# Expert stage: hidden rows transposed before the next unit's inputs; path stage: exit codes made on TensorE

## What was changed

In the path stage the instruction of `exits` goes. Its sum (STEP times the code, plus steps of 2j) is made on TensorE by two bf16 products of 256 columns that accumulate in bank 4 or 5, and `spread` reads its second operand from that bank. The order of VectorE's instructions is new. In the expert stage the hidden rows' transposes are a function of their own, which stands before the next unit's input transposes; ScalarE's copies are swapped in the same way.

```diff
-        steps_2j = carve(P)
+        steps_2j = carve(2, P, dt=BF16)
+        step_ident = carve(P, dt=BF16)
...
-                pool.tensor_scalar(steps_2j, iota_2j[:, :], STEP, None, ALU.mult).then_inc(edge_made, 1)
+                pool.memset(steps_2j[:, :, :], 0.0).then_inc(edge_made, 1)
+                pool.wait_ge(edge_made, 4)
+                pool.tensor_scalar(steps_2j[0:1, :, :], iota_2j[0:1, :].unsqueeze(1).to_broadcast([1, 2, P]), STEP, None,
+                                   ALU.mult).then_inc(edge_made, 1)
+                pool.tensor_scalar(step_ident, ident[:, :], STEP, None, ALU.mult).then_inc(edge_made, 1)
...
             @block.tensor
             def _(pe):
+                pe.wait_ge(edge_made, 9)
+                for m in range(PAIRS):
+                    exits = ps[4 + m % 2][:, 0:2 * P]
+                    pe.wait_ge(up_done, m + 1)
+                    if m > 1:
+                        pe.wait_ge(scan_done, m - 1)
+                    pe.matmul(exits, step_ident, code[:, m % 2, :], start=True, stop=False)
+                    pe.matmul(exits, ones_bf[:, :], steps_2j.rearrange("p i j -> p (i j)"), start=False, stop=True)\
+                      .then_inc(code_psum, 1)
...
                 def ups(m):
                     if m > 1:
-                        dve.wait_ge(scan_done, m - 1)
+                        dve.wait_ge(code_psum, m - 1)
...
-                def exits(m):
-
-                    own = code[:, m % 2, :].rearrange("p (i j) -> p i j", i=2)
-                    dve.wait_ge(up_done, m + 1)
-                    dve.scalar_tensor_tensor(own, own, STEP, steps_2j.unsqueeze(1).to_broadcast([P, 2, P]),
-                                             ALU.mult, ALU.add).then_inc(code_done, 1)
-
                 def spread(m):
...
-                    dve.wait_ge(code_done, m + 1)
-                    dve.tensor_tensor_scan(upper_flat[:, at], upper_flat[:, at], code[:, m % 2, :],
+                    dve.wait_ge(code_psum, m + 1)
+                    dve.tensor_tensor_scan(upper_flat[:, at], upper_flat[:, at], ps[4 + m % 2][:, 0:2 * P],
                                            0.0, ALU.add, ALU.min).then_inc(scan_done, 1)
 
                 for m in range(PAIRS):
                     above(2 * m)
                     if m:
-                        stops(m - 1)
+                        ups(m - 1)
                     along(2 * m)
                     if m:
-                        ups(m - 1)
+                        stops(m - 1)
                     above(2 * m + 1)
                     if m:
-                        exits(m - 1)
+                        spread(m - 1)
                     along(2 * m + 1)
-                    if m:
-                        spread(m - 1)
                 last = PAIRS - 1
+                ups(last)
                 stops(last)
-                ups(last)
...
-                def down(m, j):
-
-                    e = table(pe, mybir.EngineType.PE, tile_expert, m)
+                def transpose_hidden(m, j):
+
                     for u in range(U):
                         pe.wait_ge(act_ready, m * U + (u + 1))
...
                         ins.then_inc(ht_psum, 1)
+
+                def down(m, j):
+
+                    e = table(pe, mybir.EngineType.PE, tile_expert, m)
                     for u in range(U):
                         pe.wait_ge(ht_ready, m * U + (u + 1))
...
                     up(m)
+                    if not (isinstance(m, int) and m < 1):
+                        transpose_hidden(m - 1, 1 - j)
                     if not (isinstance(m, int) and m == NU - 1):
                         transpose_in(m + 1, 1 - j, before + j)
                     if not (isinstance(m, int) and m < 1):
                         down(m - 1, 1 - j)
                 transpose_in(0, 0, 0)
                 units(pe, unit)
+                transpose_hidden(NU - 1, (NU - 1) % 2)
                 down(NU - 1, (NU - 1) % 2)
...
                 def unit(m, j, before):
+                    if not (isinstance(m, int) and m < 1):
+                        hidden(m - 1)
                     if not (isinstance(m, int) and m == NU - 1):
                         inputs(m + 1)
-                    if not (isinstance(m, int) and m < 1):
-                        hidden(m - 1)
```

More of the change, by code:

```diff
@@ L868, in decoder_layer @@
         upper_done, row_done = sem("upper_done"), sem("row_done")
-        stop_done, up_done, code_done, scan_done = sem("stop_done"), sem("up_done"), sem("code_done"), sem("scan_done")
+        stop_done, up_done, code_psum, scan_done = sem("stop_done"), sem("up_done"), sem("code_psum"), sem("scan_done")
         far_psum, middle_step = sem("far_psum"), sem("middle_step")
@@ L922, in _ @@
                                 ident[0:HALF, 0:HALF].unsqueeze(1).to_broadcast([HALF, 2, HALF])).then_inc(fold_made, 1)
-                dve.wait_ge(edge_made, 7)
+                dve.wait_ge(edge_made, 9)
                 def above(i):
@@ L998, in _ @@
                 step(dve.tensor_tensor(lowest, own_row, one_back, ALU.min))
-                exits(last)
                 step(dve.tensor_tensor(from_above, own_row, one_back, ALU.is_lt))
```

## What the kernel has to compute

```python
def _dtw_cost(D):                       # R[i,j] = D[i,j] + min(R[i-1,j], R[i,j-1], R[i-1,j-1])
    ...
def _backtrack(R, T1, T2):              # from the last corner, the cheapest of the three predecessors
    ...
def _L0_ffn_ref(x, gate_w, w1, b1, ln1_g, ln1_b, w2, b2, ln_g, ln_b):
    ...
    h = jnp.einsum('td,edh->teh', xf, w1) + b1
    h = _ln(h, ln1_g, ln1_b)
    h = jax.nn.gelu(h, approximate=False)
    y = jnp.einsum('teh,ehd->ted', h, w2) + b2
    ...
x = x + _L0_attn_ref(_layernorm(x, axis=-1), ...)
x = x + _L0_xattn_ref(ctx_1024, _layernorm(x, axis=-1))
x = x + _L0_ffn_ref(_layernorm(x, axis=-1), ...)
```

## Where the time went without the edit

| | |
|---|---|
| median of 3 runs | 1670.76 us (1670.68 to 1673.7) |
| profiled execution: its time, its span | 1673.24 us, 1671.4 us |
| busy in the span: PE, DVE, ACT, POOL | 71%, 74%, 41%, 38% |
| 1000 to 1200 us (expert stage): PE, DVE, ACT busy | 192.47, 155.51, 86.55 us |
| same stretch: granted TensorE clock | 1.00 |
| 650 to 700 us (path stage): PE, DVE busy | 1.27, 48.56 us |
| same stretch: granted TensorE clock | 0.50 |

### Profiler output for the unedited kernel

How to read it: one execution, slowest core, us unless ns; L and a number is a source line. 1 busy time by engine, 2 the same in 40 slices (tenths; PEclk the granted TensorE clock), 3 DMA queues, 4 the chain that set the end, 5 groups by cost and what they waited for, 6 DMA issues and landing times. The chain is left out here.

```text
span 1671.4 us, 26229 instructions
## 1 busy us (share of the span) xinstructions
PE 1183.0 (71%) x6392; PEld 933.7 (56%) x6393; DVE 1241.0 (74%) x3225; ACT 689.7 (41%) x1768; POOL 635.5 (38%) x578
## 2 busy tenths in 40 slices
PE   5589898898998710025664399999999999999000
PEld 4578787787787610024554166667666676666000
DVE  4788878888877549976785377778777787776486
ACT  2266555664665410014443044444444444444132
POOL 4252341531523100003777333333433334334596
PEclk9799999999999765556665699999999999999555
DMA  2304034042141226526763312111121111210595
GB/s 86 101 1 139 30 108 138 0 138 86 52 138 58 82 72 244 173 96 236 253 230 115 99 50 65 52 62 60 60 66 53 61 60 58 66 49 34 206 350 204
DMA packets 130368, 176.78 MB, mean 106 GB/s; under 512 B 11660, under 2 KB 109712, under 8 KB 128016
## 3 DMA queue, kind: packets, MB, share of 16 engines
q1 hardware_dynamic: 117648, 142.53, 26.7%
q0 software_dynamic: 12672, 33.71, 5.4%
HBM read 114.05 MB, written 63.19 MB: 106 GB/s over the span
## 5 line engine op out<-in xcount | busy, mean ns | idle before, releaser
L1550 PE MATMUL bank<-arena 128*128 x1088 | 241.1, 380 | 0.5 <-ACT arena L1578 0.5
L1531 PE MATMUL bank<-arena 128*128 x544 | 240.2, 594 | 0.1
L1550 PEld LDWEIGHTS bank<-arena 128*128 128x128 f32 x1088 | 204.6, 191 | 27.2 <-issue 0.7
L1486 POOL DMA_INDIRECT pair_out_scratch<-arena x136 | 138.0, 1015 | 198.5 <-ACT arena L1585 164.7
L1622 DVE TENSOR_TENSOR arena<-bank,arena 128x512 f32<-128x512 f32 x136 | 94.0, 691 | 142.8 <-PE bank L1531 142.8
L1531 PEld LDWEIGHTS bank<-arena 128*128 128x128 f32 x544 | 103.6, 191 | 116.8 <-issue 115.1
L1184 POOL DMA_INDIRECT slots_scratch<-arena x128 | 123.8, 967 | 78.8 <-issue 72.5
L1572 ACT ACTIVATE arena<-bank 128x256 f32<-128x256 f32 x136 | 45.3, 384 | 244.1 <-PE bank L1521 244.1
L1595 ACT ACTIVATE arena<-arena 128x512 f32<-128x512 f32 x136 | 85.7, 630 | 103.2 <-DVE arena L1643 100.0
L491 PE MATMUL bank<-arena 128*128 128x256 f32 x512 | 118.1, 387 | 9.9 <-DVE arena L390 9.9
L491 PEld LDWEIGHTS bank<-arena 128*128 128x128 f32 x512 | 98.1, 194 | 26.0 <-issue 12.9
(11 more groups left out here) (258 smaller groups left out, 2791.0 us busy)
## 6 DMA issues: line engine op xcount, KB each, us to landing
arena<-slots_scratch SPq DMA_DIRECT2D x136, 129.0 KB, 2.2
arena<-x_dram SPq DMA_DIRECT2D x34, 512.0 KB, 4.4
arena<-ctx_rows_dram SPq DMA_DIRECT2D x32, 512.0 KB, 6.9
arena<-pair_out_scratch SPq DMA_DIRECT2D x32, 512.0 KB, 7.8
x_scratch<-arena SPq DMA_DIRECT2D x14, 1024.0 KB, 7.1
arena<-x_scratch SPq DMA_DIRECT2D x28, 512.0 KB, 8.0
arena<-ctx_cols_dram SPq DMA_DIRECT2D x16, 512.0 KB, 9.4
arena<-w_dram SPq DMA_DIRECT2D x16, 512.0 KB, 10.5
```

Of the source, the lines that this page charges most:

```text
L1486: pool.indirect_dma_start(out=pair_out[:, :], out_offset=bass.IndirectOffsetOnAxis(ap=dest_now[j][:, u:u + 1], axis=0), in_=y[j][:, u, :], ...
L1531: ins = pe.matmul(ps[u][:, :], xs_t[:, u, c, :], pick(w1_sb, e[u])[:, :, c, :].rearrange("p e n -> p (e n)"), start=(c == 0), stop=(c == K ...
L1550: ins = pe.matmul(ps[4 + u][:, 0:D], h_t[:, u, c, :], pick(w2_sb, e[u])[:, :, c, :].rearrange("p e n -> p (e n)"), start=(c == 0), stop=(c ...
```

## Expected

The prediction took TensorE to set the pace of the expert stage and VectorE alone to carry the path stage. It summed 1671 - 16 (expert stage) - 2 (path stage) = 1653 us, between 1645 and 1661 us.

## On the chip

Change in run time: -2.5%.

The kernel took 1632.35 us (median, 1627.22 to 1634.17) against 1672.23 us of the kernel before, measured beside it. The ratio is 0.9754, with a 95% interval of 0.9727 to 0.9782: 41 us less (36 to 46). The forecast was 1653 us, 1645 to 1661, so the direction was right and the gain more than twice as large as said.

What follows compares the result with a forecast made beforehand.

Steps and rivals of the forecast that it cites:

- the input transposes' wait for VectorE would vanish: Expert stage, TensorE: hidden rows' transposes placed first last about as long as VectorE needs, removing about 0.4 us a unit.
- The prices of TensorE's two stops in a unit: Expert stage: 0.43 us for 32 units, 14 us, and a little of the second wait's 0.2 us; 16 us in all.
- The first price: Expert stage: TensorE's wait before the input transposes, taken at 0.43 us for 32 units, 14 us.
- The second price: Expert stage: of TensorE's wait ahead of the hidden rows' transposes, about 0.2 us a unit, only a little would go.
- ScalarE would have the hidden rows out in time: Expert stage: ScalarE has its copies of the hidden rows out before the second product asks for them.
- The 6 us of idle time that the prediction gave ScalarE as its room: Expert stage: ScalarE idled about 6 us before these copies, offered in support of the hidden rows being out in time.
- The path stage was forecast at 2 us: Path stage, 32 pairs of rows on VectorE alone: perhaps 0.05 us a pair left after costs, 2 us.
- The codes from TensorE were to come 0.1 us late: Path stage: two products at the low clock take about 0.9 us, while the instructions between give about 0.8 us.
- one scan behind another does not overlap: Path stage, VectorE: along-to-spread already shows scan after scan without overlap, 0.53 us for one of 0.41.
- the price of the unfilled end: Path stage: the second scan is followed directly by the minimum that reads it, so nothing fills its end: about 0.1 us.
- the 0.33 us of the removed instruction: Path stage: one pair of rows loses the L961 instruction, 0.33 us from its start to the next.
- The prediction's strongest way to no gain: Path stage: each pair waits 0.6 us extra for the codes, 19 us, ending at 1674 us; called less likely by far.

## Afterwards

### Why the gain was twice what was forecast

**The main cause of the measured outcome** is that TensorE, which sets the pace of the expert stage, no longer stands still between its transposes. With the new order of the expert stage alone (TensorE's and ScalarE's) and the old path stage, the kernel took 1638.48 us against 1673.62 us: 35 of the 41 us. A unit of four tiles fell from 17.43 to 16.40 us, and PE was busy for 192.47 us of the stretch from 1000 to 1200 us before and for 200.00 us after.

**That the input transposes' wait for VectorE would vanish** was right. The hidden rows' transposes fill the time in which VectorE reads the last bank, and no wait of PE is listed in that stretch any more.

**The prices of TensorE's two stops in a unit were the step that failed.** The prediction took 0.43 us for the wait before the input transposes and about 0.06 us for the shorter stop ahead of the hidden rows' transposes, 0.49 us in all. Removing both gave 1.03 us.

The first price was copied from the list of waits. The list counts idle time from the end of an instruction, and a transpose is given a length of 0.273 us while the next one can start 0.109 us behind it. From start to start the stop cost 0.59 to 0.62 us. The Trainium skill says of this in "Perfetto Trace Analysis", section "Tensor Engine Instruction (MATMUL, LD_WEIGHTS)", that the end of a matmul in the profile is an estimate made from its size and a delay for memory, while its start is reported; the 0.273 and 0.109 us of this trace agree.

The second price was the larger miss. The prediction said that "a little of" this stop would go, and gave no reason for the size; the whole stop went. It was 0.28 to 0.32 us and 0.48 to 0.53 us in turn, and listed (as 0.3 us) in only 6 of 11 units, because the same overlap shortened it in the list. Its cause had not been asked for. The diff shows it: `down` begins by reading four expert numbers into registers, and before, this stood right behind the wait for VectorE's bank. The change splits the function, so the read now stands behind transposes that wait for nothing. In the kernel before, with only that read moved ahead of the input transposes, the kernel took 1658.45 us against 1673.62 us: about 14 us less, and a unit 17.02 us in place of 17.43 us, which is 0.41 us for this stop. The remaining 0.62 us a unit is put down to the first stop; this part is the difference between two kernels, as no kernel removed the first stop and kept the second. The Trainium skill's "Perfetto Trace Analysis", section "Sequencer Loop", has a sequencer push an engine's instructions into a queue and execute control instructions itself, one after the other. What was measured fits that. How deep the queue is no run here shows.

Together: 30 units at 1.03 us are 31 us, and the first three units gave 3.7 us together, by the 3.8 us of the second, in which TensorE had waited for VectorE at each tile. The forecast had 16 us. Over the 30 units the second stop makes up about 10.5 us of the shortfall and the first about 6 us; the first units make up most of the rest.

**That ScalarE would have the hidden rows out in time** was right, but only because its own order was changed too. With TensorE's new order and ScalarE's old one the kernel took 1682.5 us, slower than before the change: ScalarE waited 7.86 us for the input transposes and then held up the second product for 1.24 us by the list, 1.40 us from start to start. The 6 us of idle time that the prediction gave ScalarE as its room stood before the copies of the inputs; before those of the hidden rows it had been 0.5 us a unit (5.3 us in 11 waits).

**The path stage was forecast at 2 us and gave about 6.** Alone it took the kernel from 1673.62 to 1668.08 us, and a pair of rows went from 2.63 to 2.45 us. Two terms were too pessimistic. The codes from TensorE were to come 0.1 us late (0.9 us for the way there and back against 0.8 us of other instructions). From the end of `ups` they had 0.77 us until `spread` started and needed about 0.67 us, by modelled ends, so they came about 0.1 us early and cost nothing. And the claim that one scan behind another does not overlap came from a single pair. The 0.53 us between the two starts occurred once in 31 pairs; the others show 0.33 or 0.34 us. The prediction gave this term no size: 0.33 less 0.1 and 0.1 leaves 0.13 us, so the 0.05 us it arrived at charges about 0.08 us for it. What was right is the price of the unfilled end: `above`, which reads the scan's result, now starts 0.45 us (mean) behind the second `along`, where an instruction between them had started after 0.34 us: 0.11 us of the 0.33 us of the removed instruction given back. Small changes at the other starts took another 0.05 us, so 0.17 us a pair was left, or about 5.5 us over 32 pairs.

**The prediction's strongest way to no gain**, each pair of rows waiting 0.6 us longer for the codes from TensorE, did not occur.

### What to carry to other kernels

Price a stop of a pipelined engine from the start of one instruction to the start of the next, less what the same instructions need where nothing stops them; here, idle time counted from modelled ends was too small at each stop and left short ones out. When a wait is removed, look at what stands behind it in the same queue: register reads there were not hidden as long as the wait blocked, and moving them alone may bring a good part of the gain. When one engine's order is changed, change the engines that hand it its data in the same way, however idle they are, and measure a typical pair of instructions in several places before it carries a term.

### What the runs showed of the hardware that had not been expected

- The read of four numbers into TensorE's registers, when it stood right behind a blocked wait, cost about 0.4 us a unit (17.43 against 17.02 us); placed behind work that did not wait, it cost nothing that shows: 8 transposes and the start of the second product were 0.87 us apart.
- A scan of 128x256 that reads one operand from a PSUM bank in f32 took 0.69 us, against a mean of 0.67 us with that operand in bf16 in SBUF.
- TensorE's granted clock stayed at 0.50 (1.2 GHz) in the path stage although it now ran two products for each pair of rows, 10.33 us of the 50 us from 650 to 700 us. Two bf16 products of 256 columns and the way there and back still fitted into 1.19 us.
